# A four-layer graph network on one Trainium2 core: its set-up stage put in another order

### What does this kernel compute?

```python
edge_index = jnp.stack([src, dst])
h = jnp.maximum(_layernorm(x, axis=-1), 0.0)
x = x + _L0_gnn_ref(h, edge_index, edge_weight, W0, b0, W1, b1, W2, b2)
h = jnp.maximum(_layernorm(x, axis=-1), 0.0)
x = x + _L1_gnn_ref(h, edge_index_t, kernel, kernel_attention)
h = jnp.maximum(_layernorm(x, axis=-1), 0.0)
x = x + _L2_gnn_ref(h, edge_weight1, edge_index, Wq, Wk, We, Wv, Wo, ...)
h = jnp.maximum(_layernorm(x, axis=-1), 0.0)
x = x + _L3_gnn_ref(h, src, dst, edge_weight, edge_weight_n2, decay_lam)  
```

### What does the change do?

The features are loaded first, on ACT's queue, without the wait for the padding except for the last block; the 13 vector loads follow. SP loads the rows of edges and the weights only once the last indirect DMA has landed. ACT does the first layer norm's rectification too (`by_act`), right after the feature copies and before anything of the blocks. It also copies all ten block groups, and sums the two coverage masks with an accumulating copy each. PE's centring, which stood after the coverage sum, moves ahead of the block groups; DVE's part of it, which stood after the key, moves ahead of the coverage's difference. DVE loses the subtraction, the sum, its five block copies and its eight rectifications.

```diff
-        def centre(name, HT, SQ, RS):
+        def centre(name, HT, SQ, RS, by_act=False):
...
                     nc.scalar.activation(chunk(SQ, c), ps[c][:, 0:CH], ACT.Square).then_inc(sqd, 1)
+                    if by_act:
+                        nc.scalar.activation(chunk(HT, c), ps[c][:, 0:CH], ACT.Relu).then_inc(pos, 1)
...
-                for c in range(NC):
+                for c in () if by_act else range(NC):
...
+            def copied(i):
+                if i < n_blk:
+                    return t_act, i + 1
+                return (t_dve, (i - n_blk) // 2 + 1) if i % 2 else (t_act, n_blk + (i - n_blk) // 2 + 1)
...
                         sp.dma_start(first_i[:, :], dst.rearrange("(r e) -> r e", e=SRL)[:, 0:1]).then_inc(fst_ld, 16)
+                    sp.wait_ge(blk_g[3], 32)
...
                 def _(act):
+                    for a, z in ((0, NB // 2), (NB // 2, NB - 1)):
+                        act.dma_start(xrows[:, a:z, :], ...).then_inc(x_ld, 16)
+                    act.wait_ge(made, at["pad_x"])
+                    act.dma_start(xrows[0:N - (NB - 1) * P, NB - 1, :], x[(NB - 1) * P:N, :]).then_inc(x_ld, 16)
...
-                    act.wait_ge(made, at["pad_x"])
-                    for a, z in ((0, NB // 2), (NB // 2, NB - 1)):
-                        act.dma_start(xrows[:, a:z, :], ...).then_inc(x_ld, 16)
-                    act.dma_start(xrows[0:N - (NB - 1) * P, NB - 1, :], x[(NB - 1) * P:N, :]).then_inc(x_ld, 16)
...
+                    act.wait_ge(made, at["eps"])
+                    c_act(act)
                     act.wait_ge(lsteps, 2)
                     act.wait_ge(blk_g[2], 32)
                     nc.scalar.activation(c_w3[:, :, :], c_w[:, :, :], ACT.Exp, scale=lam[0:HB, :]).then_inc(cexp, 1)
-                    copies(act, nc.scalar.copy, t_act, range(0, n_blk, 2))
-                    c_act(act)
+                    copies(act, nc.scalar.copy, t_act, range(8))
+                    for i, a in enumerate((cov, cov2)):
+                        act.wait_ge(csteps, 8 + i)
+                        nc.scalar.activation(a[:], a[:], ACT.Copy, accum_out=cov_a[:, i:i + 1]).then_inc(cov_s, 1)
+                    copies(act, nc.scalar.copy, t_act, range(8, n_blk))
...
-                    dve.wait_ge(csteps, 9)
-                    V.tensor_tensor(cov[:], cov[:], cov2[:], ALU.subtract).then_inc(csteps, 1)
-                    dve.wait_ge(csteps, 10)
-                    V.tensor_reduce(covs[:], cov[:].rearrange("p h e -> p (h e)"), AX_X, ALU.add).then_inc(csteps, 1)
-                    copies(dve, V.tensor_copy, t_dve, range(1, n_blk, 2))
+                    c_dve(dve)
+                    dve.wait_ge(cov_s, 2)
+                    V.tensor_tensor(covs[:], cov_a[:, 0:1], cov_a[:, 1:2], ALU.subtract).then_inc(csteps, 1)
...
-                    dve.wait_ge(t_act, n_blk // 2)
-                    dve.wait_ge(t_dve, n_blk // 2)
+                    dve.wait_ge(t_act, n_blk)
...
-                    c_dve(dve)
...
                 def _(pe):
+                    pe.wait_ge(x_cp, -(-NB // 4))
+                    pe.wait_ge(srch, 3)
+                    pe.wait_ge(wx, 1)
+                    c_pe(pe)
...
-                            pe.wait_ge(t_dve if i % 2 else t_act, (i - 4) // 2 + 1)
+                            pe.wait_ge(*copied(i - 4))
...
-                    c_pe(pe)
```

More of the change, by code:

```diff
@@ L236, in gnn @@
             cov, cov2 = sb("covered", [HB, 2, CAP]), sb("covered2", [HB, 2, CAP])
-            covs = sb("covered_sum", [HB, 1])
+            covs, cov_a = sb("covered_sum", [HB, 1]), sb("covered_sums", [HB, 2])
             miss = sb("uncovered", [P, 2])
@@ L252, in gnn @@
             blk_g = [sem(f"block_{n}_gathered") for n in ("dst", "src", "w", "n")]
-            csteps, cexp, cov_pe = sem("block_rows_steps"), sem("block_decay"), sem("coverage_summed")
+            csteps, cexp, cov_s, cov_pe = sem("block_rows_steps"), sem("block_decay"), sem("coverage_rows"), sem("coverage_summed")
             rsteps, lsteps = sem("row_steps"), sem("lam_steps")
@@ L260, in gnn @@
             k1T = sb("k1_turned", [P, P])
-            c_pe, c_act, c_dve, _, _ = centre("ln0", H0T, xrows.rearrange("p b d -> p (b d)"), RS0)
+            c_pe, c_act, c_dve, _, _ = centre("ln0", H0T, xrows.rearrange("p b d -> p (b d)"), RS0, by_act=True)
             def rows_group(r, a, h):
@@ L357, in _ @@
                 def _(act):
+                    for a, z in ((0, NB // 2), (NB // 2, NB - 1)):
+                        act.dma_start(xrows[:, a:z, :], x[a * P:z * P, :].rearrange("(b p) d -> p b d", p=P)).then_inc(x_ld, 16)
+                    act.wait_ge(made, at["pad_x"])
+                    act.dma_start(xrows[0:N - (NB - 1) * P, NB - 1, :], x[(NB - 1) * P:N, :]).then_inc(x_ld, 16)
                     with nc.allow_non_contiguous_dma(reason="vectors of one value a partition"):
@@ L363, in _ @@
                             act.dma_start(vec[:, i:i + 1], v_.rearrange("(p o) -> p o", o=1)).then_inc(v_ld, 16)
-                    act.wait_ge(made, at["pad_x"])
-                    for a, z in ((0, NB // 2), (NB // 2, NB - 1)):
-                        act.dma_start(xrows[:, a:z, :], x[a * P:z * P, :].rearrange("(b p) d -> p b d", p=P)).then_inc(x_ld, 16)
-                    act.dma_start(xrows[0:N - (NB - 1) * P, NB - 1, :], x[(NB - 1) * P:N, :]).then_inc(x_ld, 16)
                     for i, b in enumerate(range(0, NB, 4)):
@@ L520, in _ @@
                         turn(i)
-                    pe.wait_ge(csteps, 11)
+                    pe.wait_ge(csteps, 10)
                     nc.tensor.matmul(ps[7][:, 2:3], ones[0:HB, :], covs[:], start=True, stop=True).then_inc(cov_pe, 1)
[L524 to L528, removed]
-                    c_pe(pe)
                     for i in range(n_blk, len(groups)):
@@ L537, in _ @@
                     pe.wait_ge(v_ld, 16 * 13)
-                    pe.wait_ge(t_dve, len(groups) // 2)
+                    pe.wait_ge(*copied(len(groups) - 1))
                     nc.tensor.transpose(ps[3][:, 0:P], k1x[:, 0:D], ident[:]).then_inc(k_pe, 1)
```

### Where does the old version spend its time?

The page is one execution under the profiler, slowest core; times in us unless marked ns, Lnnn a source line. Parts: engine busy times, 40 slices in busy tenths (PEclk is TensorE's granted clock), DMA queues, the critical chain, the costliest instruction groups (busy, mean ns, idle before and its releaser), DMA issues. The chain is left out here.

```text
span 2537.9 us, 39348 instructions
## 1 busy us (share of the span) xinstructions
PE 2286.5 (90%) x13976; PEld 1857.7 (73%) x13976; DVE 1656.1 (65%) x3523; ACT 1247.9 (49%) x3186; POOL 762.7 (30%) x846
## 2 busy tenths in 40 slices
PE   4899999979999999888679889989999989985799
PEld 3799999955454545788568888889898889873444
DVE  4899999930000001799579989989999989983200
ACT  2799999930000000788235555555555555552400
POOL 2000000000000000000057777777777777750000
PEclk8899999979999999999889999998989999997799
DMA  4145434577788693755045455554545555440485
GB/s 100 40 130 156 142 111 138 154 232 268 235 314 285 239 315 115 130 106 115 19 145 165 138 165 145 158 164 138 164 138 165 144 158 165 139 132 27 169 305 184
DMA packets 449917, 409.34 MB, mean 161 GB/s; under 512 B 195434, under 2 KB 346964, under 8 KB 449706
## 3 DMA queue, kind: packets, MB, share of 16 engines
q1 hardware_dynamic: 406116, 299.56, 38.8%
q0 software_dynamic: 38432, 105.45, 14.1%
q10 hardware_dynamic: 5158, 1.61, 0.3%
HBM read 275.48 MB, written 110.58 MB: 152 GB/s over the span
## 5 line engine op out<-in xcount | busy, mean ns | idle before, releaser
L1588 POOL DMA_INDIRECT l_kv_rows<-rows_kv,src_i x784 | 741.9, 946 | 1014.7 <-POOLq L93 775.2
L1047 PE MATMUL psum<-l_dense_in,l_h_rows 128*128 128x512 f32 (+1 forms) x1050 | 419.5, 549 | 19.0 <-PEq L93 19.0
L1750 PE MATMUL psum<-w_onehot,w_lo_weighted 128*128 128x200 f32 (+5 forms) x1960 | 397.1, 351 | 9.5 <-DVE w_onehot L1660 9.5
L1750 PEld LDWEIGHTS psum<-w_onehot,w_lo_weighted 128*128 128x128 f32 x1960 | 353.1, 200 | 44.1 <-DVE w_onehot L1660 12.6
L715 PE MATMUL psum<-w_onehot,w_lo_weighted 128*128 128x200 f32 (+5 forms) x1960 | 376.7, 338 | 3.8 <-ACT w_lo_weighted L734 3.8
L1660 DVE TENSOR_SCALAR w_onehot<-psum,blk_key 128x200 f32<-128x200 f32 (+5 forms) x980 | 364.1, 414 | 0.0
L715 PEld LDWEIGHTS psum<-w_onehot,w_lo_weighted 128*128 128x128 f32 x1960 | 338.1, 192 | 24.5 <-DVE w_onehot L687 3.9
L1047 PEld LDWEIGHTS psum<-l_dense_in,l_h_rows 128*128 128x128 f32 x1050 | 182.2, 191 | 193.8 <-issue 193.8
L734 ACT ACTIVATE w_lo_weighted<-w_lo,blk_w 128x128 f32<-128x128 bf16 x980 | 310.7, 407 | 10.4 <-DVE w_lo L684 10.1
L1614 ACT ACTIVATE w_lo_weighted<-w_lo,blk_w 128x128 f32<-128x128 bf16 x980 | 307.4, 392 | 0.3 <-DVE w_lo L1654 0.3
L1089 DVE TENSOR_TENSOR l_layer_out<-psum,dinv_bcast 128x512 f32<-128x512 f32 (+1 forms) x21 | 13.1, 624 | 427.3 <-PE psum L1047 412.2
(11 more groups left out here) (275 smaller groups left out, 2671.7 us busy)
## 6 DMA issues: line engine op xcount, KB each, us to landing
l_dense_in<-dense_w SPq DMA_DIRECT2D x120, 1280.0 KB, 5.7
dense_w<-w_columns SPq DMA_DIRECT2D x26, 1600.0 KB
dense_w<-w_columns SPq DMA_DIRECT2D x12, 3200.0 KB
counts<-w_count_columns SPq DMA_DIRECT2D x25, 800.0 KB, 5.2
l_kv_rows<-rows_kv,src_i POOLq DMA_INDIRECT x784
l_q_window<-rows_q SPq DMA_DIRECT2D x196, 32.0 KB
rows_kv<-l_qkv_rows SPq DMA_DIRECT2D x5, 640.0 KB
l_dense_in<-dense_w SPq DMA_DIRECT2D x20, 132.5 KB
```

Source lines behind the costliest of these rows:

```text
L1047: last = nc.tensor.matmul(ps[i % 4][:, 0:w], HR[:, l % 2, h, :], RG[:, u % RING, h % HS, 0:w], start=(h == 0), stop=(h == NB - 1 and not o ...
L1588: pool.indirect_dma_start(out=KV[:, k, t, :], out_offset=None, in_=t_kv, in_offset=bass.IndirectOffsetOnAxis(ap=srcI[:, g, t:t + 1], axis= ...
L1750: last = nc.tensor.matmul(B_PS[j % 2][:, a:a + n], BLW[:, j % SL, t, :], BOH[:, j % SL, o:o + n], start=(t == 0), stop=(t == TB - 1), skip ...
```

### How long did it take before?

| what | value |
|---|---|
| median of 3 runs | 2542.61 us (2542.06 to 2545.05) |
| the profiled execution, its own time | 2539.67 us |
| its span in the trace | 2537.9 us |
| mean granted TensorE clock | 0.945 of full |
| PE, DVE, ACT, POOL busy over the span | 90%, 65%, 49%, 30% |
| first stage, from the start to the next stage's first instruction | 78.4 us |

### What was expected?

A chain of waits, not any engine, was taken to bound the first stage. Centring out of the middle (13.7 us) plus an earlier key (4.5) gave 18.2 saved: 2542.6 to 2524.4 us, range 2518.5 to 2532.

### Did it help?

The kernel now needs 0.78% less time.

| what | before | changed |
|---|---|---|
| median, 5 runs each on one chip | 2544.0 us (2542.06 to 2545.05) | 2526.67 us (2518.08 to 2529.4) |
| the profiled execution, own time / span | 2539.67 / 2537.9 | 2522.45 / 2520.7 |
| mean granted clock over the span | 0.945 | 0.938 |
| second stage's first instruction | 78.4 | 54.84 |
| from there to the end | 2459.5 | 2465.9 |

The ratio is 0.9922 (0.991 to 0.9934): 0.8% faster, 17.3 us by the medians and 17.2 by the spans. The forecast was 18.2. But the first stage alone gave 23.6 us, and 6.4 of them are missing at the end. So two things need explaining: why the stage gave 5 us more than the sum, and where 6 us went.

A forecast was written before the change was run, and what follows sets the result against it.

The forecast's parts named there:

- tail: End of the first stage, from the key to the next stage: rows of edges, nearly all DVE, 12.6 us as before.
- both sums: ACT's two accumulating copies of the coverage masks, before the key: 2.9 us, bounds 2.5 and 4.
- Loads and start: Start of the first stage: features land at about 11, vector issues end at 13.3, centring starts at about 18.3.
- The slower rival: Each of ACT's 13 vector issues is held 6.1 us behind the features: kernel 55 us slower, 2597; chance 0.04.
- The centring's size: First layer norm's centring, first matmul to root: 15.3 us as before, from 18.3 to 33.6.
- The rival with the full clock: PE does the centring at full clock, 10.1 us instead of 15.2: 23 saved, 2519.5; chance 0.12.
- the main sum: All terms of the first stage added: stage ends at 60.2, 18.2 us saved, 2524.4; chance 0.60.
- The block groups: PE's groups after the centring take 0.92 us each at half clock; ACT's copy of the eighth ends at 41.6.
- The search "not on the path": Search and gathers come 5.3 us earlier, `c_w` at 28.3, but this does not count because ACT is later.
- The table load: A load between Sqrt and Exp on ACT adds 1.28 us, without the skill's drain of 1.38.
- Rows and weights last: SP's loads issued from 31.5 are in by about 43, before the key at 47.6, so hidden.

The follow-up runs named there:

- profiles of the result, second, third: Three profiles of the changed kernel, nothing altered between them: spans 2520.7, 2518.3 and 2518.3 us.
- the second (25.4): The changed kernel timed again, unaltered, against the kernel before: 2520.01 us against 2545.38, ratio 0.9902.
- the last kernel: Changed kernel with Exp before the root, plus earlier row loads, row work in DVE's idle time, an earlier coverage sum, reordered block groups: 2507.98 us, ratio 0.9866.

### Why was the prediction right, and where its terms were off?

The time fell where it was forecast, 2526.7 against 2524.4, and the mechanism is the one named: the centring left the gap between key and tail, and ran beside the search and the gathers. Step by step (us; changed kernel, profiles of the result, second, third):

| step | predicted | measured |
|---|---|---|
| features landed | 11 | 10.15, 9.71, 10.05 |
| vector issues end | 13.3 | 12.14, 11.68, 12.04 |
| centring starts | 18.3 | 17.73, 16.23, 17.64 |
| centring, to the root's end | 15.3 | 12.5, 11.8, 15.3 |
| `c_w` in use | 28.3 | 30.4, 29.1, hidden |
| Exp starts | 34.9 | 31.68, 30.40, 34.30 |
| eighth copy done | 41.6 | 36.8, 35.6, 40.1 |
| both sums | 2.9 | 2.7, 2.6, 2.6 |
| key done | 47.6 | 42.29, 41.10, 45.77 |
| tail, to the next stage | 12.6 | 12.6, 12.6, 12.6 |
| stage | 60.2 | 54.8, 53.6, 58.3 |

* **Loads and start.** The term held: 0.6 to 2.1 us early. The third issue took 1.44 us, near the lower bound of its hold (0 to 6.1). The slower rival's mechanism exists: with SP's loads beside them the vector issues were held 0.48 us longer apiece. That is a third of the 1.4 from which it would have decided, and in the changed kernel SP's wait removes it. What removed it was not that the features drain soon, but that nothing else drained beside them.
* **The centring's size.** This is the mis-sized term: 15.3 was taken from a centring that ran at half clock at its start and its end (the windows of the kernel before read 0.50 from 50 to 54, and 0.50 again in the earlier trace rows at 63), and two of three profiles took 11.8 and 12.5, with the clock at full from before their start until 26.9 and 27.7. In the third it rose only at 21.9, 4.3 us into the centring. The rival with the full clock had 10.1 to the root and 23 us for the stage; measured was 22.6 as a mean. What spoke for it was weaker than it looked: the 1.00 of the earlier trace rows at 20 us, like most of the first 27.7 us behind the 0.76 of the earlier trace rows, has no clock record behind it. For the stage that was nearer than the main sum; the total was nearest the main sum in the first timing (17.3) and above both in the second (25.4).
* **The block groups.** Also mis-sized: 0.92 us a group was the half clock's. In the profile of the result the first groups took that, and groups 6 to 9 some 0.5 (1.00 for the two of `c_dl`). The eighth copy came 5.1 us after the Exp's start, where the sum had 41.6 - 34.9 = 6.7.
* **The search "not on the path".** Right only in the sum's own terms. `c_w` came 2.1 us later than its 28.3 and the centring ended 3.4 earlier than 33.6, so the slack of 5.3 us shrank to nothing: in two of three profiles ACT and PE wait for `c_w`. With `c_w` at 33.6, as before, the groups would have started some 3 to 4.5 us later there; that is an estimate from 33.6 less 30.4 and 29.1, since no run moves the search alone.
* **The table load** cost 1.28 us and no more: 30.39 + 1.28 = 31.67, and the Exp starts at 31.68. In the third profile it starts 0.02 us behind the root's end, so nothing stands ahead of it either. The Trainium skill (ScalarE: Activation LUTs, "What ACT_TABLE_LOAD costs") gives 1.28 us for the load, which agrees, and 1.38 for a drain, which no load in these traces shows. Taking the load out from ahead of the Exp gained nothing, since PE, not the Exp, paces the copies that the key waits for: the eighth ended 6.4 us after `c_w` either way.
* **ACT's new work** paid: giving it back to DVE cost 4.4 us against the mean, and 5.8 to 6.6 counted from the Exp, since ACT has eight copies done by the time DVE has compared.
* **Rows and weights last** were hidden: no wait of DVE at L461, PE's wait for `attr_row` was 0.25 us, at 40.17, before the forecast 43.
* **The median.** That the first timing agreed with 18.2 to a microsecond is partly chance. The stage gave 5 us more than that, and the measured difference of medians was 17.3 once and 25.4 once. The mean difference of three profiled spans is 21.0, that of the medians of all executions 21.9.

Still open: why the clock rises at 13.3 us in one execution and at 21.9 in another of the same kernel, and what makes the rest's spread ahead of the last gather.

### What carries over to other kernels?

Where a stage is a chain of waits, look for a block of work whose inputs are early and which stands alone late in the chain, and put it beside the longest wait: here 12 to 15 us of centring moved beside the search gave 10. What is loaded first decides it, and holding back loads that nobody needed yet was worth 8 us, because beside them the features landed at 20.55 instead of 10.15. Once one cover is used up (here `c_w` and the centring met within 0.6 us), making either side shorter gains nothing: move the next block into the next idle time, as the last kernel did for another 10 us of the stage.

### What did the runs show of the hardware?

* Issues of tiny loads on a queue are held behind large ones ahead of them, and longer while another queue's loads compete: 3.72 and 2.19 us for two loads that take 0.98 and 0.46 without the competition, and 0.39 and 0.47 with nothing ahead of them (the kernel before).
* A clock of 1.00 in a window can mean that nothing was recorded. In the windows of the third profile of the changed kernel (first fence) and of the first (second fence) the same stretch of the same code shows 1.00, and 11 against 17 matmuls; but the third has no clock record before 21.9 us, the first from 17.4 on. In the third the first three chunks come 1.27 us apart, in the first 0.77. The pace of 1.27 is that of the kernel before at a recorded clock of 0.50: there the windows from 50 to 54 have 6 matmuls of the centring in 3.8 us. That the clock before the first record is the half one is worked out from this pace; no record shows it.

```profile
17.00:23.00 6.00, 5.37 (x11) 2.95 (x11) 1.34 (x5) 3.40 (x9) 3.59 (x4) 1.00 0.32 88
```

```profile
17.00:23.00 6.00, 5.37 (x17) 3.08 (x17) 1.47 (x5) 4.91 (x13) 3.46 (x4) 1.00 0.30 86
```

* A 1.6 MB store issued 0.5 to 1.2 us ahead of a gather goes with a gather 3 to 4 us longer, one issued 0.25 us behind it with none: less than half a microsecond of relative timing goes with over 2 us.
* The accumulating copy of 98 x 1280 takes 1.27 to 1.34 us and the separate read of the accumulator 0.20 to 0.26, of which the next copy hides most: the two copies start 1.26 us apart.
